# Second layer's output projection two places later, third layer's query bias scaled one iteration later

### What does this kernel compute?

```python
def _L0(x, c):   # 16 heads of 16, layer norm of x ahead, MLP 256 -> 1024 -> 256 behind
    ...
def _L1(hidden, c, mask):            # 32 query heads of 8, 8 key heads; the layer changed here
    q, k, v = hidden @ Wq + bq, c @ Wk + bk, c @ Wv + bv
    scores = einsum('bkgld,bksd->bkgls', q, k) * scale + mask   # a float mask
    out = einsum('bkgls,bksd->bkgld', softmax(scores), v)       # reshaped to (b, l, 256)
    x = out @ Wo + bo + hidden
    return (x - mean(x)) * rsqrt(var(x) + EPS) * gamma + beta
def _L2(c, x, mask):                 # keys are c and x together (two key tiles), MLP behind
    q = (latents @ q_w + q_b) / DH
    ...
def _L3(x, c):   # layer norm of c ahead, gated residual
    ...
x = _L0(x, c); x = _L1(x, c, mask); x = _L2(c, x, mask2); x = _L3(x, c)
```

### Which lines change?

The lowest place of O is four places behind TO's when the iteration belongs to the second layer (the only one with a float mask), and stays at two elsewhere. Worked through `spread`, O moves from place 12 to 14 in iterations 10 to 13, from 14 to 15 in iterations 14 and 15 (the last place, which NP has too), from 11 to 12 in iteration 8, and stays at 12 in iteration 9. TO, Q, K, V and NP stay where they are. The third layer's query bias is scaled at the first unit of iteration 13 instead of iteration 12; its first use is in iteration 14.

```diff
@@ def spread(i)
     for key, cost in work:
         want = int(done / total * places) if total else 0
-        low = {"F": 0, "V": 1, "TO": 4, "O": placed.get("TO", 0) + 2, "Q": placed.get("TX", 0) + 2,
+        turn = 4 if layer_of(i).float_mask else 2
+        low = {"F": 0, "V": 1, "TO": 4, "O": placed.get("TO", 0) + turn, "Q": placed.get("TX", 0) + 2,
                "K": placed.get("TC", 0) + 2, "TL": placed.get("O", 0) + 2,
                "M": placed.get("F", 0) + 2}.get(key[0], 0)
@@ VectorE's loop over the units
-                    if n == first_unit[12]:
+                    if n == first_unit[13]:
                         scale_query_bias(LAYERS[2])
```

### Where does the old version spend its time?

One profiled execution on the slowest core, in us unless ns is written; L12 is line 12 of the kernel. 1 busy time (PEld: TensorE's weight loads), 2 busy tenths in 40 slices (PEclk: granted clock), 3 DMA queues, 4 the chain that ended last, 5 costly groups with the idle time before them and its releaser, 6 DMA issues.

```text
span 1261.5 us, 29206 instructions
## 1 busy us (share of the span) xinstructions
PE 983.9 (78%) x10976; PEld 854.8 (68%) x10976; DVE 758.6 (60%) x2901; ACT 612.8 (49%) x1483; POOL 483.1 (38%) x437
## 2 busy tenths in 40 slices
PE   2666777778788967676687767888888988889987
PEld 2656767667777855565566656777777877778765
DVE  6564655554566756365576565666666666557764
ACT  2253445443476656465565333554544554454543
POOL 2263444443454545254353132332332433442320
PEclk9797999999999978787887887999999999989998
DMA  3973444453234325523533664352562434247771
GB/s 98 241 196 66 108 113 100 86 135 63 72 70 87 84 53 103 100 72 62 112 94 84 151 130 101 102 126 80 123 135 74 98 79 91 66 97 163 174 161 43
DMA packets 117546, 132.21 MB, mean 105 GB/s; under 512 B 15760, under 2 KB 103840, under 8 KB 111648
## 3 DMA queue, kind: packets, MB, share of 16 engines
q1 hardware_dynamic: 85440, 98.73, 34.7%
q10 hardware_dynamic: 31968, 31.61, 10.7%
HBM read 91.76 MB, written 38.54 MB: 103 GB/s over the span
## 4 chain that ended last, share of the span: by engine, by line
PE 53%; DVE 14%; ACT 11%; DMA 9%; issue 6%; POOL 5%; SPq 1%; ACTq 1%; DVEq 0%; POOLq 0%
PE ps_s L736 28%; DMA c_lo<-ct 6%; PE ps_d L937 6%; PE ps_b L908 4%; PE ps_b L919 3%; PE ps_b L910 3%; PE ps_a L885 3%; PE ps_s L750 3%; DVE m_neg L1376 3%; ACT parts L1052 2%; PE ps_d L947 2%; DVE t L1276 2%; ACT t L1068 2%; ACT t L999 2%; POOL w_big_lo L1494 2%
## 5 line engine op out<-in xcount | busy, mean ns | idle before, releaser
L1153 ACT ACTIVATE probs<-ps_b 128x512 f32<-128x512 f32 x384 | 212.3, 596 | 198.7 <-PE ps_b L910 129.3
L1376 DVE TENSOR_REDUCE m_neg<-ps_a 128x4 f32<-128x512 f32 (+1 forms) x256 | 164.2, 683 | 43.2 <-PE ps_a L885 43.1
L908 PE MATMUL ps_b<-stacks 97*128 97x128 bf16 x1024 | 143.9, 230 | 38.2 <-ACT m_rows L1146 38.0
L1511 POOL TENSOR_TENSOR parts<-t,parts 128x512 bf16<-128x512 f32 x72 | 82.7, 1148 | 229.6 <-DVE parts L1286 229.6
L885 PE MATMUL ps_a<-stacks 97*128 97x128 bf16 (+1 forms) x1280 | 123.9, 236 | 26.1 <-DVE m_neg L1366 21.7
L910 PE MATMUL ps_b<-m_rows,select 128*128 128x128 bf16 x1024 | 143.4, 229 | 0.0
L908 PEld LDWEIGHTS ps_b<-stacks 97*128 97x128 bf16 x1024 | 102.7, 103 | 52.4 <-ACT m_rows L1146 48.9
L937 PE MATMUL ps_d<-probs,values 128*32 128x128 f32 x3072 | 133.4, 295 | 0.0
L885 PEld LDWEIGHTS ps_a<-stacks 97*128 97x128 bf16 x1280 | 85.6, 100 | 41.5 <-DVE m_neg L1366 25.9
L1276 DVE SCALAR_TENSOR_TENSOR t<-ps_s,cols_L,parts 128x256 f32<-128x256 f32 (+1 forms) x104 | 45.8, 479 | 105.9 <-ACT parts L1052 105.9
L910 PEld LDWEIGHTS ps_b<-m_rows,select 128*128 128x128 bf16 x1024 | 105.8, 103 | 0.2
(11 more groups left out here) (180 smaller groups left out, 2927.8 us busy)
## 6 DMA issues: line engine op xcount, KB each, us to landing
q_parts<-parts SPq DMA_DIRECT2D x32, 384.0 KB, 2.8
k_parts<-parts SPq DMA_DIRECT2D x32, 384.0 KB, 2.7
stacks<-q_parts SPq DMA_DIRECT2D x32, 384.0 KB
stacks<-k_parts SPq DMA_DIRECT2D x96, 128.0 KB
stacks<-k_parts SPq DMA_DIRECT2D x32, 384.0 KB
stacks<-q_parts SPq DMA_DIRECT2D x32, 256.0 KB
x_in<-x_after ACTq DMA_DIRECT2D x24, 256.0 KB, 9.1
x_tok<-x_after ACTq DMA_DIRECT2D x24, 256.0 KB, 5.7
```

The lines of the kernel that those rows point to most:

```text
L908: nc.tensor.matmul(to, k_stack(i)[0:ROWS, k, (h0 + u) // layer.group, cut], q_stack(i)[0:ROWS, h0 + u, cut], start=True, stop=False)
L1153: nc.scalar.activation(probs[:, (2 * n + f) % 4, :], ps_b[f][:], ACT.Exp, scale=-1.0 if is_masked(n) and f else 1.0).then_inc(*b_out.rise( ...
L1376: nc.vector.tensor_reduce(out=m_neg[:, p, f * (U // 2):(f + 1) * (U // 2)], in_=ps_a[f][:].rearrange("p (h k) -> p h k", h=U // 2), axis=A ...
L1511: nc.gpsimd.tensor_tensor(out=parts[n % 2][0:rows_n, 2, 0:tiles, :], in0=temp(key)[0:rows_n, 0:tiles, :], in1=parts[n % 2][0:rows_n, 1, 0: ...
```

### How fast was the old version?

| what | value |
|---|---|
| median of three runs | 1261.45 us |
| profiled execution, its own time | 1263.34 us |
| its span in the profile | 1261.5 us |
| TensorE busy (PE) | 983.9 us, 78% |
| VectorE busy (DVE) | 758.6 us, 60% |
| ScalarE busy (ACT) | 612.8 us, 49% |
| GpSimd busy (POOL) | 483.1 us, 38% |
| second layer's maxima, first to last start | 337.0 to 681.4 us |

### Did it help?

Faster: a run takes 2.5% less time than it did.

The kernel takes 1229.88 us after the change (median of four runs, 1225.54 to 1232.91) beside 1262.97 us before (1253.95 to 1267.45). The ratio is 0.9754, with a 95% interval of 0.9712 to 0.9797: 31 us faster, 26 to 36 by the interval.

What follows compares the result with a forecast made beforehand. In the second layer TensorE is bound by waits more than by its own work. Bias 9 + projection waits 16 + clock 4 - deduction 4 = 25 us, from 1261.5 to about 1236 us, range 1225 to 1248.

Steps and rivals of the forecast that it cites:

- The query bias: Second layer, iteration 12: VectorE's 11.4 us vector wait and TensorE's 8.5 us behind it vanish, giving back 9 us with clock.
- The output projection: Iterations 10 to 15: TensorE waits 21.2 us for p_lo, its chain being longer than a unit; about 16 us return.
- The clock: Projection matmuls behind idle time run at 415 against 277 ns, about 1 us more each; 4 of 6 us return.
- The deduction: 4 us off: projection close before normalisation, so VectorE and GpSimd start late; next to nothing gained in iterations 14 and 15.
- The rival: Late projection blocks VectorE, maxima 2 us late in six iterations, bias's 9 us reappears: 1273 us; slower by over 1%: 0.02.

### Why was the prediction right, and which step of it was not?

**What was forecast.** 1236 us, in a range of 1225 to 1248; measured 1229.88 us against 1262.97 before (ratio 0.9754, 0.9712 to 0.9797). The forecast gain was 25 us, the measured one 31 us (26 to 36).

**The main cause.** Before the change TensorE stood idle for 21.2 us in front of six output projections of the second layer (iterations 10 to 15), because p_lo, the low part of the transposed outputs that GpSimd computes, wasn't ready, and for 8.5 us more behind one wait of VectorE for a vector of the third layer. The change fills or removes both: with the projection's move alone the kernel was 17.3 us faster, with the query bias's alone 11.4 us, together 28.7 us beside 31.0 for the whole. From the mask's clamp in iteration 10 to that in iteration 14, the same work in every kernel, the bias alone saved 7.2 us, the projection alone 19.9 and both together 28.0. In that stretch, with 1341 matmuls before and after, TensorE's idle time fell from 56.3 to 32.3 us and its busy time from 123.5 to 119.4 us.

**The query bias: right.** I expected 9 us, from 8.5 us of TensorE's wait and the clock. The bias alone gave 11.4 us (7.4 to 15.4) by the kernel's time and 7.2 us in the stretch from clamp to clamp, where TensorE's waits for the stored context tiles took 2.2 us back. The wait was there because VectorE had to have the whole set of column vectors, of which the last landed 11.4 us after VectorE came for it (VectorE came at 512.6 us, and the loads were issued only from 515.8 to 520.5), and because VectorE takes its work in order: the maxima of the next unit stood behind it.

**The output projection: the wait and its size right, its reason mostly wrong.** The step that failed is that TensorE waits because "the chain over ScalarE, VectorE and GpSimd is longer than an unhindered unit" of attention. The chain is the copy of the transposes (t) on ScalarE, its rounded high part (p_hi) on VectorE and the remainder (p_lo) on GpSimd. With its steps put first on every engine it took 3.8 us in iteration 11 instead of 6.2, beside the 3.4 us after which TensorE comes for it: too long by 0.5 us, not by 2.9. The six waits came mostly from GpSimd's order. In iteration 10 before the change VectorE had p_hi done at 460.69 us, but GpSimd was still at a weight chunk's low part (w_big_lo, 3.56 us from 458.65), then did the residual's add (x_tok, 1.25 us), and started p_lo at 463.39. The timeline of the kernel before shows it, with start, length, engine and instruction:

```profile
458.65 3.56 POOL L1494 TENSOR_TENSOR w_big_lo<-raw,w_big_hi 128x256 fp32r<-128x256 f32 x4
...
459.77 0.92 DVE L1223 CAST p_hi<-t 128x512 fp32r<-128x512 f32 x1 [0.93 <-ACT t L995]
...
462.17 1.25 POOL L1527 TENSOR_TENSOR x_tok<-x_tok,row_L_o 128x512 f32<-128x512 f32 x1
463.39 1.26 POOL L1485 TENSOR_TENSOR p_lo<-t,p_hi 128x512 fp32r<-128x512 f32 x1
...
464.70 0.58 PE L736 MATMUL ps_s<-w_small_hi,p_hi 128*128 128x256 f32 x1 [4.84 <-POOL p_lo L1485]
```

From the end of p_hi to the start of p_lo there are 2.7, 1.8, 2.3, 2.3, 1.8 and 2.4 us in the six iterations, 13.3 us of the 21.2. With p_lo moved ahead of that work on GpSimd alone, the projection left in its old place and the bias moved, the waits were 6.2 us and the kernel took 1228.65 us (ratio 0.9755); with the same order on every engine 3.2 us and 1231.01 us (ratio 0.9768). Neither differs from the change itself by more than the noise. So the change pays by letting TensorE do more attention before it asks for p_lo (one unit more in iterations 10 to 13), not by making p_lo earlier: from the start of the transposes to the end of p_lo iteration 11 takes 6.2 us before and after.

The Trainium skill says, under "PSUM — Partial Sum Buffer", in the section "Engine vs sequencer instructions", that the queues of ScalarE, VectorE and GpSimd are strict FIFO. The trace agrees: p_lo waits with its input done 2.7 us earlier, and starts at 463.39 us as the add before it ends.

**The clock: right in kind and size.** The forecast had 1 us of lower clock behind each of six waits and counted on 4 us of it. The twelve matmuls of iteration 11's projection began 0.21 us apart before and 0.12 us apart after, so they take about 2.6 and 1.4 us, which is 1.2 us for one projection. Iteration 14's had only 1.8 us of wait before and ran mostly at the full clock already. Over the stretch of four iterations the granted clock rose from 0.83 to 0.88, between the two levels of 1.2 and 2.4 GHz, and TensorE's busy time fell by 4.0 us for the same matmuls.

The Trainium skill says in "TensorE: Matmul & The Clock Gate", in the section "Wait — 56ns, not 53.3ns?", that start to start takes N ÷ 1.2 GHz cold and N ÷ 2.4 GHz and 2.5 ns warm; for 256 columns that is an estimate of 213 and 109 ns. The trace agrees at the lower level (0.21 us) and shows 0.12 us at the upper.

**The deduction: too large in four iterations, right in two.** The forecast for the projections was 16 us of waits and 4 of clock, less 4 us for the sums, root and normalisation that now stand close behind the projection. In iterations 10 to 13 that deduction doesn't show: 16.0 us of waits for p_lo stood there before, and with the projection's move alone the stretch shrank by 19.9 us. VectorE did get a new wait for the root, 3.8 us in all where it was 0.3, but its waits for the projection fell from 19.7 to 3.7 us. For iterations 14 and 15, where the projection moves by one place only and shares the last one with the normalisation, the forecast was next to nothing, and that held: from the clamp of iteration 14 into iteration 16 the kernel takes 64.1 us after and 63.9 before, although the waits for p_lo fell from 5.2 to 0.5 us, because TensorE then waited for other things (8.5 us instead of 4.4 for stored context tiles, 3.0 instead of 1.2 for the heads' outputs). With the projection back in its old place in these two iterations the stretch was 66.6 us and the kernel 1235.25 us (ratio 0.9795, 0.9742 to 0.9848), which overlaps the whole change. The two kernels with p_lo put ahead and the projection left in its old place took 58.3 and 59.9 us there. Each of these stretches is from one execution, and two kernels with the same order there differ by 2.7 us.

**The rival.** It had the late projection hold VectorE up by more than was won, and the bias hand its 9 us to the next wait, 1273 us. It did not come: with the projection moved alone the kernel was 17.3 us faster. TensorE's waits for the maxima fell from 20.0 to 12.7 us, but 8.5 of the 20.0 were the wait behind the bias; the others rose by 1.2 us. That small rise and the last two iterations are all that the traces show of the rival.

**What is left over.** The profiled pair differs by 32.2 us at its end, and by 28.7 us at the end of iteration 15's projection. The 3.5 us behind that arose where the order of work is the same in both. Two executions wander by as much ahead of the second layer, where both kernels also do the same work: one copy on ScalarE starts at 165.39 us before and at 168.42 after. So these 3.5 us can't be put down to the change.

### What carries over to other kernels?

Where an engine waits for the end of a chain over several engines, compare the end of each step with the start of the next before calling the chain long: here most of the lateness (13.3 of 21.2 us) was other work queued ahead of the last step on GpSimd. There are two cures then, a consumer that comes later with useful work in between, or the step moved to the head of its engine's queue. Here they gave the same time within the noise. Either gives back what was waited only where nothing else is late: in iterations 10 to 13 the waits turned into time saved, in iterations 14 and 15 the consumer's move turned them into other waits. A load needed once should be waited for at a point where it has surely landed: on an engine that feeds others in order, its wait is everybody's wait.

### What did the runs show of the hardware beside this?

TensorE's waits are worth more than their length. For the same 1341 matmuls it was busy 123.5 us at a mean granted clock of 0.83 and 119.4 us at 0.88, and after the 2.9 us of idle time in iteration 11 the projection's matmuls took 0.41 us each, where they took 0.28 us without that idle time, in the kernel after.

VectorE's rounding of the same 128x512 tile (p_hi) took 0.84 to 1.17 us in iterations 10 to 14 before the change, with GpSimd at work on w_big_lo beside it, and 0.42 to 0.43 us in the same iterations with GpSimd idle, when p_lo came first on GpSimd alone. Work on GpSimd does not always go with the longer time: with the projection moved alone, iteration 10's took 0.43 us at 461.10 us, while w_big_lo ran on GpSimd from 460.19.

A wait that is gone can come back at the next late load. TensorE's waits ahead of the key projections are 19.6 us from 400 to 680 us before (10.9 put down to the transfer of c_lo, 8.7 to "issue") and 19.5 after (14.9 and 4.6). The sums are equal but the waits are not the same ones: the longest in iteration 14 fell from 7.6 to 4.0 us, and that in iteration 15 grew from 4.4 to 8.5.
